# The last five up units of the expert stage, split into high and low parts by transfers and a negation

### What is the reference?

```python
h = h + attention(layernorm(h))
x = layernorm(h)                                   # (8, 257, 512)
q = (x @ Wq).reshape(b, t, H, 2, DK)               # H = 4, K = 8, NK = 128, E = 4096
s1, i1 = top_k(einsum(q1, keys1), K)
s2, i2 = top_k(einsum(q2, keys2), K)
final_scores, pk_idx = top_k(s1[..., :, None] + s2[..., None, :], K)
final_indices = take_along_axis(i1 * NK + i2, pk_idx)
hidden = silu(einsum('btd,bthkd->bthk', x, e_down[final_indices])) * relu(final_scores)
h = h + einsum('bthk,bthkd->btd', hidden, e_up[final_indices])
```

### What was edited?

Five units instead of two are split (chunks 22 to 31), so `SPLIT_UP` goes from 28 to 22. None of the five passes through the raw slots. GpSimd's queue loads each with rounding into a high tile, ScalarE writes its negative into the low tile, in steps 17, 18, 19, 21 and 22, and an accumulating transfer adds the source. The first three go into weight slots 0 to 2, the last two into rows 0 to 3 of the ring of down rows. `high` and `low` for the late units leave ScalarE and VectorE.

```diff
-LATE = UNITS - 2
+LATE = UNITS - 5
...
+    def late(self, u, down):
+        n = u - LATE
+        if n < self.EARLY:
+            return self.H[n][:, :], self.L[n][:, :]
+        rows = slice(2 * (n - self.EARLY), 2 * (n - self.EARLY) + 2)
+        return (t[:, rows].rearrange("p r d -> p (r d)") for t in (down.H, down.L))
...
+    def bring_late(self, pool, down):
+        def round_in(u):
+            if u == LATE:
+                pool.wait_ge(self.used, U_UP)
+            if u - LATE >= self.EARLY:
+                pool.wait_ge(down.used, down.SLOTS + 2 * (u - LATE - self.EARLY) + 2)
+            high, _ = self.late(u, down)
+            pool.dma_start(high, self.source[u]).then_inc(self.late_highs[u - LATE], 16)
+
+        for u in range(LATE, LATE + self.EARLY):
+            round_in(u)
+        for u in range(LATE, UNITS):
+            pool.wait_ge(self.late_negated, u - LATE + 1)
+            _, low = self.late(u, down)
+            pool.dma_start(low, self.source[u], accum_op=ALU.add).then_inc(self.late_lows[u - LATE], 16)
+            if u + self.EARLY < UNITS:
+                round_in(u + self.EARLY)
+
+    def late_negative(self, act, u, down):
+        act.wait_ge(self.late_highs[u - LATE], 16)
+        high, low = self.late(u, down)
+        act.activation(low, high.bitcast(F32), ACT.Copy, scale=-1.0).then_inc(self.late_negated, 1)
...
-    UP_AHEAD = 4
+    LATE_STEPS = (17, 18, 19, 21, 22)
...
-                stream.wait_split(pe, u)
+                pe.wait_ge(stream.late_lows[u - LATE], 16)
...
-                    last = split_product(pe, o, [(*stream.part(u, part, f), self.WH[:, c % 2], self.WL[:, c % 2])], start, stop)
+                    last = split_product(pe, o, [(*stream.late_part(u, part, f, down), self.WH[:, c % 2], self.WL[:, c % 2])], start, stop)
...
-            if c % 2 == 0 and LATE <= self.next_late(c) < UNITS:
-                stream.high(act, self.next_late(c))
             for n in highs:
                 down.negative(act, n)
                 break
+            if c in self.LATE_STEPS:
+                stream.late_negative(act, LATE + self.LATE_STEPS.index(c), down)
...
-            if c % 2 and LATE <= self.next_late(c - 1) < UNITS:
-                self.stream.low(dve, self.next_late(c - 1))
...
-                for u in [*range(stream.WHOLE), *range(stream.READY, UNITS)]:
+                for u in [*range(stream.WHOLE), *range(stream.READY, LATE)]:
...
                 down.bring(pool, range(down.SLOTS, ROWS))
+                stream.bring_late(pool, down)
```

More of the change, by code:

```diff
@@ L145, in __init__ @@
         self.early_lows = [core.sem(f"w_early_lows{n}") for n in range(self.EARLY)]
+        self.late_highs = [core.sem(f"w_late_highs{n}") for n in range(UNITS - LATE)]
+        self.late_lows = [core.sem(f"w_late_lows{n}") for n in range(UNITS - LATE)]
+        self.late_negated = core.sem("w_late_negated")
         self.negated, self.highs, self.lows, self.used = core.sems("w_", "negated highs lows used")
@@ L152, in slot @@
     def slot(self, u):
-        return (u - self.WHOLE) % self.SLOTS if u < U_UP else (u - LATE) % self.EARLY
+        return (u - self.WHOLE) % self.SLOTS
     def nth(self, u):
-        return u - self.READY if u < U_UP else U_UP - self.READY + u - LATE
+        return u - self.READY
     def raw_nth(self, u):
@@ L179, in load @@
             before = n - self.RAWS if n - self.RAWS < self.WHOLE else n - self.RAWS + self.EARLY
-            if self.READY <= before < U_UP or before >= LATE:
+            if self.READY <= before < U_UP:
                 sp.wait_ge(self.lows, self.nth(before) + 1)
@@ L196, in high @@
         self.wait_loaded(act, u)
-        if u >= LATE:
-            act.wait_ge(self.used, U_UP)
-        elif u - self.WHOLE >= self.SLOTS:
+        if u - self.WHOLE >= self.SLOTS:
             act.wait_ge(self.used, u - self.SLOTS + 1)
@@ L215, in part, with late_part @@
         return self.H[self.slot(u)][:, c], self.L[self.slot(u)][:, c]
+    def late(self, u, down):
[4 more added lines that the diff above has]
+        return (t[:, rows].rearrange("p r d -> p (r d)") for t in (down.H, down.L))
+    def late_part(self, u, half, a, down):
+        c = slice(half * D + a * P, half * D + (a + 1) * P)
+        return [t[:, c] for t in self.late(u, down)]
+    def bring_late(self, pool, down):
[18 more added lines that the diff above has]
+        act.activation(low, high.bitcast(F32), ACT.Copy, scale=-1.0).then_inc(self.late_negated, 1)
 class DownRing:
@@ L1334, in turned_with @@
         return self.RG * (i // TT + 1)
-    def next_late(self, c):
-        return U_UP + (c + self.UP_AHEAD) // 2
     def halves(self, c):
```

### What does the profiler show before the change?

How to read it: one execution, slowest core, us unless ns; L and a number is a source line. 1 busy time by engine, 2 the same in 40 slices (tenths; PEclk the granted TensorE clock), 3 DMA queues, 4 the chain that set the end, 5 groups by cost and what they waited for, 6 DMA issues and landing times.

```text
span 320.6 us, 7549 instructions; the slowest of 8 cores (318.6 to 320.6 us)
## 1 busy us (share of the span) xinstructions
PE 297.0 (93%) x2354; PEld 276.9 (86%) x2354; DVE 236.6 (74%) x543; ACT 214.8 (67%) x557; POOL 56.8 (18%) x86
## 2 busy tenths in 40 slices
PE   3898997979999999988999989999999999998993
PEld 3777787868899999888999989999999999986893
DVE  3979798667866666636566577699999989888362
ACT  1497767467688877645765255998999988981100
POOL 4012005200333233101120000103533512000000
PEclk9999999999999999999999999999999999999998
DMA  7959200745799999905877400506799998322402
GB/s 182 311 166 152 47 2 2 175 157 135 182 254 241 272 243 257 268 30 139 199 225 213 147 3 0 133 0 126 158 242 212 214 204 163 111 89 67 131 2 66
DMA packets 18582, 47.44 MB, mean 148 GB/s; under 512 B 2032, under 2 KB 3312, under 8 KB 18416
## 3 DMA queue, kind: packets, MB, share of 16 engines
q0 software_dynamic: 10368, 21.17, 33.1%
q1 hardware_dynamic: 8176, 25.79, 25.5%
HBM read 46.43 MB, written 0.53 MB: 146 GB/s over the span
## 4 chain that ended last, share of the span: by engine, by line
PE 72%; DVE 13%; issue 7%; ACT 5%; DMA 1%; DVEq 0%; ACTq 0%
PE psum L95 44%; PE psum L1292 14%; PE psum L1311 4%; DVE m_z L376 2%; PE psum L1076 1%; DVE tokens L524 1%; DMA m_inputs<-mix 1%; PE psum L1256 1%; PE psum L714 1%; DVE w_low L206 1%; ACT t_exp L890 1%; PE psum L612 1%; ACT e_v L1373 1%; PE psum L707 1%; DVE n_centred L723 1%
## 5 line engine op out<-in xcount | busy, mean ns | idle before, releaser
L1373 ACT ACTIVATE e_v<-e_second,e_first 128x128 f32<-128x128 f32 x224 | 68.8, 399 | 0.0
L1292 PE MATMUL psum<-e_w,w_raw 128*128 128x258 f32 x224 | 53.4, 381 | 0.0
L95 PE MATMUL psum<-x_high,w_high 128*128 128x258 f32 x176 | 50.7, 288 | 1.0 <-DVE w_low L206 1.0
L247 POOL DMA_DIRECT2D d_low<-down_rows x32 | 28.0, 876 | 132.9 <-ACT d_low L241 130.6
L1463 DVE SCALAR_TENSOR_TENSOR e_v<-e_v,e_tau 128x512 f32<-128x512 f32 x64 | 46.3, 745 | 6.9 <-ACT e_v L1373 6.7
L206 DVE TENSOR_TENSOR w_low<-w_raw,w_high 128x1024 fp32r<-128x1024 f32 x31 | 37.9, 1225 | 17.0 <-ACT w_high L201 17.0
L95 PE MATMUL psum<-x_low,w_high 128*128 128x258 f32 x176 | 49.8, 283 | 0.0
L95 PE MATMUL psum<-x_high,w_low 128*128 128x258 f32 x176 | 49.5, 281 | 0.0
L201 ACT CAST w_high<-w_raw 128x1024 fp32r<-128x1024 f32 x31 | 32.5, 1050 | 22.8 <-DMA w_raw<-weights 13.6
L1292 PEld LDWEIGHTS psum<-e_w,w_raw 128*128 128x128 f32 x224 | 40.4, 190 | 4.6
L95 PE MATMUL psum<-x_high,d_high 128*128 128x258 f32 x128 | 39.9, 311 | 0.0
(11 more groups left out here) (239 smaller groups left out, 663.5 us busy)
## 6 DMA issues: line engine op xcount, KB each, us to landing
w_raw<-weights SPq DMA_DIRECT2D x47, 512.0 KB, 5.5
d_high<-down_rows POOLq DMA_DIRECT2D x32, 256.0 KB, 7.2
d_low<-down_rows POOLq DMA_DIRECT2D x32, 256.0 KB, 6.9
w_high<-weights POOLq DMA_DIRECT2D x3, 512.0 KB, 8.9
w_low<-weights POOLq DMA_DIRECT2D x3, 512.0 KB, 7.4
m_steps<-steps POOLq DMA_DIRECT2D x1, 1024.0 KB, 9.0
out<-tokens SPq DMA_DIRECT2D x4, 129.0 KB, 3.1
m_inputs<-mix SPq DMA_DIRECT2D x1, 259.0 KB, 3.5
```

What stands on the lines that cost most here:

```text
L95: last = pe.matmul(out, w, v, start=start and n == 1, stop=stop and n == 3 * len(terms))
L247: pool.dma_start(self.L[:, c % self.SLOTS], self.source[c], accum_op=ALU.add).then_inc(self.lows[c % self.IN_FLIGHT], 16)
L1292: last = pe.matmul(o, stream.raw(u, part, f), self.WF[:, c % self.WS], start=start, stop=stop)
L1373: made = act.activation(self.V[:, i % self.VS, h, r], self.S2[:, y * KH + h], ACT.Identity, bias=self.S1[:, y * KH + h, rg * self.RG + r:r ...
```

### How long did it take before?

| what | value |
|---|---|
| time, three runs | median 324.09 us (322.19, 324.09, 351.56) |
| profiled execution: its own time, span of its slowest core | 322.18 us, 320.6 us |
| spans of the 8 cores | 318.6 to 320.6 us |
| TensorE busy (matmul) | 297.0 us, 93% |
| VectorE, ScalarE, GpSimd busy | 236.6, 214.8, 56.8 us |
| 290 to 305 us: TensorE, VectorE, ScalarE busy of 15 | 13.76, 8.20, 1.92 us |
| 290 to 305 us: granted clock, DMA share | 1.00, 0.33 |
| 260 to 275 us: VectorE, ScalarE busy of 15, DMA share | 13.03, 13.89 us, 0.82 |

### What was predicted before the run?

From about 283 us TensorE was taken to bound the kernel, but for one stop near 290 us. 1.9 less 0.3 gave 1.6 us saved, hence 321.6 us, between 319.0 and 324.6, with chance 0.93 for within 2%.

### Faster or slower?

The edit saved 0.66% of the run time.

The changed kernel takes 320.25 us (median of 8 runs, 319.94 to 320.82), the kernel before 322.56 us (median of 8 runs). The ratio is 0.9934, with a 95% interval of 0.9918 to 0.9951: 2.1 us less, at least 1.6 and at most 2.6 us. The slow runs of a kernel (here the one before at 351.56 us) are left out of the ratio, and of every median time from here on, which for the kernel before is 322.19 us over the other seven runs and 322.24 us over twelve later ones. By these medians the change saves 1.9 to 2.0 us.

The account below looks back on a forecast made before the run.

Parts of the forecast that it names:

- Six ups at 0.31 us less, 1.9 us in all: On TensorE's chain, raw ups of chunks 22 to 27 become split, 1.43 instead of 1.74 us each: 1.9 us less.
- The first split chunk may wait some 0.1 us on VectorE: VectorE gains a cast and a subtraction for six chunks but has room; only the first split chunk may wait, 0.1 us.
- The first negation on ScalarE overfills its gap by 0.2 us, which goes on the chain: Between sums ending at 282.4 us and silu at 283.3 us, a 1.05 us negation adds 0.2 us toward TensorE's stop.
- The second negation, ahead of the last six sums, fits in the lead that ScalarE has over VectorE there: On ScalarE ahead of the last six sums, the second negation should fit in their lead over VectorE.
- The transfers come in time: On GpSimd's queue, first high part lands near 279 us, first low near 291, fifth low near 307, ahead of need.
- the slow case: Transfers on the queue take twice as long, fifth low part lands near 328 us, kernel about 339 us; chance 0.04.
- The time to start from, 323.15 us, the mean of 322.2 and 324.1: Whole kernel before the change: undisturbed runs of 322.2 and 324.1 us, from which the saving was taken.

### Why the forecast held, and where its terms were off

The kernel became faster by 2.1 us by the ratio (0.9934, interval 0.9918 to 0.9951) and by 1.9 us by the medians (322.19 and 320.25 us), and the main cause is TensorE's pace in six ups, those of chunks 22 to 27, behind its last stop near 290 us, where in both kernels it waits 1.5 us for VectorE, which is late with selecting the last gates. With a raw f32 product a turn and an up take 2.18 us, with three fp32r products 1.88 us. That it is this and not the new route of the units was shown both ways. With the new route in full but raw products for these six chunks the kernel took 322.1 us, ratio 0.9995 to the one before, and the stretch from VectorE's first weighting to its first final addition went back from 93.22 to 94.77 us (94.75 before). With the old route and only the six ups split, it took 320.60 us, ratio 0.9943, and the stretch was 93.24 us. The two together account for 1.53 us of the gain; the rest is taken up below.

Point by point:

- **Six ups at 0.31 us less, 1.9 us in all.** Right in mechanism, a little large in size: the period fell by 0.30 us, 1.8 us for six. The Trainium skill (FP8 and Floating Point Precision, TensorE Precision Notes) says that true FP32 takes four passes through the array; three in place of four would be an estimate of 1.31 us from the raw up's 1.74 us. The trace agrees in direction only: the split up takes 1.43 us.
- **The first split chunk may wait some 0.1 us on VectorE.** It waits 0.23 us: 1.67 us stand on the chain where the later split ups have 1.44. VectorE comes from the selection of the last item and now has a cast and a subtraction to do before TensorE may start; the subtraction ends at 297.18 us, and TensorE loads the first weights at 297.40 us, after 0.23 us idle. The profile names no releaser for this idle time, so that VectorE is its cause is argued: with the old route and only the pace changed the first split up is as long (1.68 us), which leaves out the transfers, and in the kernel before, where VectorE was more than 1 us ahead, it takes 1.43 us. This step was mis-sized, by half.
- **The first negation on ScalarE overfills its gap by 0.2 us, which goes on the chain.** This step failed: it cost nothing. From the eight sums to the last silu it is 3.34 us before and after. The forecast took the copy's whole recorded duration, 1.05 us, but two negations in a row start 0.95 us apart (282.20 and 283.15 us, in the kernel with a second negation put in), since the records of neighbours overlap. The gap was 0.06 us longer than that. That the gap is on the chain was right: with the second negation, silu, stop and end all came 0.89 us later and the kernel took 321.0 us, where the changed kernel takes 320.25.
- **The second negation, ahead of the last six sums, fits in the lead that ScalarE has over VectorE there.** Right: the last sums end at 291.65 us, 0.95 us before VectorE turns to them. VectorE took up the last item's remaining heads 1.58 us after the item before it was closed, in both traces (289.83 to 291.41 us before, 291.02 to 292.60 us after), and from first weighting to stop it was 70.01 us before and 70.00 us after.
- **The transfers come in time.** Right, and the three that were given a time came 0.7 to 2.2 us earlier than forecast. The forecast was read from a core of the trace of before; the core profiled after runs 1.2 us behind that one (269.14 and 270.33 us at GpSimd's last down row), so 1.2 us are taken off its times to compare them. The first high part is issued at 270.87 us and lands 7.1 us later, at 278.0, which is 276.8 against a forecast of 279, and more than five microseconds ahead of its negation at 283.48 us. The first low part lands at 291.5 us (285.07 and 6.4), 290.3 against 291, and well ahead of its up at 297.43 us. The fifth low part lands at 306.6 us (300.76 and 5.8), 305.4 against 307, ahead of its first up, that of chunk 30, at about 312.2 us. The slowest of the five low parts took 9.6 us on this core, so the slow case, in which each takes twice its time, had no part in it. That the route runs on GpSimd's queue agrees with the Trainium skill (DMA: Bandwidth & Descriptors, SWDGE vs HWDGE vs iDMA), where both a float32r destination and an accumulating write are for transfers issued by GpSimd only; no run here tried another.
- **The time to start from, 323.15 us, the mean of 322.2 and 324.1.** Too high by about 1 us: the kernel before takes 322.2 us in the median. Most of the distance between the forecast time of 321.6 us and the measured 320.25 us is this, and not the change.

The sum of the terms as measured is 1.8 less 0.23, which is 1.57 us, against 1.6 us forecast and 1.53 us read from the stretch on an undelayed core. That the sum fits so well is luck: a gain in pace put 0.1 us too large and a wait put 0.1 us too small cancelled against a negation put 0.2 us too large.

The measured gain is 0.4 us (medians) to 0.6 us (ratio) more than these 1.5 us, with an interval whose low end of 1.6 us almost reaches them. This remainder is not assigned to a cause, but the traces show where it lies. On core 0 the span from first to last instruction fell by 1.8 us, from 320.1 to 318.3: 1.53 us of it in the stretch, 0.16 us before VectorE's first operation, which waits for the inputs, and 0.10 us behind the first final addition, where the outputs are stored. In between, from VectorE's first operation to its first weighting, it is 215.18 us before and 215.17 us after. Both ends differ from core to core and from run to run: VectorE's first operation started at 4.05 to 4.62 us on the eight cores before, at 4.11 to 4.34 us after, and at 4.09 to 4.70 us with the new route and the old pace, and the output stores of a core took from 1.8 to 3.4 us to land, in the median. With the new route and the old pace the times would allow up to 0.5 us from the route at these ends, where the best value is 0.2 us (ratio 0.9995, low end 0.9984).

### What carries over to other kernels?

Where TensorE runs without a gap up to the end, the price of a faster product form is its period difference times its count; take the period from start to start out of the chain of waits, not the record's duration, and then check the first use, where the operands' preparation comes straight behind another engine's last long duty. An operation that is put into another engine's idle gap is priced in the same way, by start-to-start distance: here 0.95 us fitted in a gap of 1.01 us for nothing, and the next 0.95 us cost 0.89. Taking five raw loads, two copies and two long subtractions off queues and engines that had slack brought nothing that could be measured: with the new route and TensorE's old pace the stretch was 94.77 us, in the kernel before 94.75.

### What did the runs show of the hardware?

- The landing of the output stores seems to depend on the neighbouring core. In the trace of before, the median of core 6's and of core 7's four stores was 1.9 us each, while core 7 ran about 1.8 us behind core 6; on cores 0, 1, 2, 4 and 5, which finished together with their neighbours, it was 3.0 to 3.2 us (core 3: 2.4). In the trace after, it was core 5 that was behind, and cores 4 and 5 had 1.8 and 2.0 us, all others 2.8 to 3.4 us. So a core that arrives late gives much of it back: before, core 7 began its final additions 1.97 us after core 0 (316.36 and 314.39 us) and its span was 0.3 us longer (320.4 and 320.1 us). The trace with the old pace on the new route fits: cores 0 and 1, both undelayed, had 2.9 and 3.1 us, and the other three pairs, each with one late core, 1.8 to 2.4 us. No experiment was made on this.
- One to three of the eight cores fell about 1.7 us behind in every profiled execution, nine in all, always between the first squares of the layer norm near 54 us and its inverse roots near 60 us. What held them up is TensorE's granted clock: on the nine late cores it was 0.50 to 0.67 of full speed in both stretches from 54 to 56 and from 56 to 58 us, and 1.00 on all 31 others. On core 7 before it was 0.50 from 54.5 to 57.5 us, which is the level of 1.2 GHz, and 16 products took 3.27 us there, where 14 on core 6 took 1.56 us. The rows of core 7 and of core 6 before, from 54 to 56 us, with the clock in the third column from the end:

```profile
54.00:56.00 2.00, 2.00 (x13) 2.00 (x13) 1.24 (x4) 0.87 (x2) 2.00 (x6) 0.58 0.04 8
```
```profile
54.00:56.00 2.00, 2.00 (x20) 2.00 (x19) 0.99 (x3) 0.65 (x2) 2.00 (x6) 1.00 0.04 8
```

From 52 to 54 us TensorE had been busy for 0.81 of 2 us on core 7 and 0.82 on core 6, so the rows do not show why one core's clock fell and the other's did not. All of this lies ahead of the expert stage and moves the cores' positions, not the stretch that the change shortened.
